# Cross-attention and a mixture of experts on one core: VectorE's order at the boundary of periods, the spread of inverse sums, and the last period's projections

**Profiler page.** One profiled execution on the slowest core, in us unless ns is written; L12 is line 12 of the kernel. 1 busy time (PEld: TensorE's weight loads), 2 busy tenths in 40 slices (PEclk: granted clock), 3 DMA queues, 4 the chain that ended last, 5 costly groups with the idle time before them and its releaser, 6 DMA issues.

```text
span 497.9 us, 9933 instructions
## 1 busy us (share of the span) xinstructions
PE 447.1 (90%) x3899; PEld 302.3 (61%) x3900; DVE 211.4 (42%) x599; ACT 143.2 (29%) x208; POOL 190.0 (38%) x328
## 2 busy tenths in 40 slices
PE   7998879888889889797949999999999999999995
PEld 3443324333334434242516889999999999899894
DVE  5877345647575576763732331131131131313211
ACT  1135526454455555456202210010110110111000
POOL 5753530946949571838183131111110111131212
PEclk9999979898999899898959999999999999999999
DMA  7999835433324342424115160250340430634000
GB/s 193 280 237 212 259 98 176 143 103 112 130 89 136 114 152 102 149 103 140 43 61 177 41 229 22 62 196 22 112 140 18 148 119 22 230 117 149 8 22 13
DMA packets 49957, 60.77 MB, mean 122 GB/s; under 512 B 4802, under 2 KB 40617, under 8 KB 49904
## 3 DMA queue, kind: packets, MB, share of 16 engines
q1 hardware_dynamic: 42224, 47.49, 31.4%
q0 software_dynamic: 3456, 7.35, 4.2%
q10 hardware_dynamic: 4224, 5.21, 3.5%
HBM read 31.79 MB, written 26.62 MB: 117 GB/s over the span
## 4 chain that ended last, share of the span: by engine, by line
PE 73%; DVE 10%; DMA 6%; issue 4%; ACT 2%; SPq 2%; POOL 1%; another core or an unknown queue 1%; ACTq 0%; DVEq 0%; POOLq 0%
PE tps L1799 11%; PE wk L1809 11%; PE tps L1819 11%; PE wk L1827 10%; PE wk L1611 5%; PE wk L1419 5%; PE tps L1532 4%; DMA sums<-shared 3%; PE wk L1560 3%; PE tps L1503 3%; PE nat L1837 2%; DVE rowmax L998 2%; ACT shared L760 2%; PE tps L1529 1%; DMA mask_u<-in_mask 1%
## 5 line engine op out<-in xcount | busy, mean ns | idle before, releaser
L721 POOL DMA_INDIRECT out_x<-attn_mem,dest x40 | 39.1, 977 | 184.8 <-DVE attn_mem L1322 182.1
L760 ACT ACTIVATE shared<-tps,mask_key 77x1024 f32<-77x1024 f32 x64 | 67.6, 1105 | 45.6 <-PE tps L1532 38.5
L1809 PE MATMUL wk<-w_sb,shared 128*128 128x256 f32 x256 | 57.7, 379 | 0.0
L1799 PE MATMUL tps<-shared,w_sb 128*128 128x256 f32 x256 | 56.6, 379 | 0.8 <-ACT shared L863 0.8
L1819 PEld LDWEIGHTS tps<-shared,w_sb 128*128 128x128 f32 x480 | 56.0, 192 | 0.8
L1819 PE MATMUL tps<-shared,w_sb 128*128 128x128 f32 x480 | 56.0, 275 | 0.0
L1827 PE MATMUL wk<-w_sb,shared 128*128 128x256 f32 x240 | 54.3, 379 | 0.0
L1799 PEld LDWEIGHTS tps<-shared,w_sb 128*128 128x128 f32 x256 | 48.6, 190 | 7.5 <-issue 1.0
L1809 PEld LDWEIGHTS wk<-w_sb,shared 128*128 128x128 f32 x256 | 48.0, 190 | 6.2
L1322 DVE SCALAR_TENSOR_TENSOR attn_mem<-wk,gate,x_sb 128x256 f32<-128x256 f32 x31 | 15.0, 484 | 78.9 <-PE wk L1827 41.7
L1827 PEld LDWEIGHTS wk<-w_sb,shared 128*128 128x128 f32 x240 | 44.5, 190 | 5.4
(11 more groups left out here) (217 smaller groups left out, 620.9 us busy)
## 6 DMA issues: line engine op xcount, KB each, us to landing
w_sb<-in_w SPq DMA_DIRECT2D x12, 1024.0 KB, 8.7
strips<-shared SPq DMA_DIRECT2D x28, 256.0 KB, 3.7
slot_rows<-zeros SPq DMA_DIRECT2D x1, 5340.0 KB, 32.8
x_sb<-slot_rows SPq DMA_DIRECT2D x7, 667.5 KB
x_sb<-in_x SPq DMA_DIRECT2D x8, 512.0 KB, 9.4
w_sb<-in_w ACTq DMA_DIRECT2D x4, 1024.0 KB, 7.3
out_x<-base SPq DMA_DIRECT2D x8, 512.0 KB
attn_mem<-strips SPq DMA_DIRECT2D x28, 128.0 KB
```

Source lines behind the costliest of these rows:

```text
L721: pool.indirect_dma_start(out_rows, bass.IndirectOffsetOnAxis(ap=dest[n % 2][:, c:c + 1], axis=0), y_sb[n % 2][:, c, :], None, bounds_chec ...
L760: act.activation(probsT[0:SK, r % 2, 2 * i:2 * i + 2, :], tps[0:SK, 2 * i:2 * i + 2, :], ACT.Exp, bias=mask_key[:, g // GPB:g // GPB + 1]) ...
L1799: last = pe.matmul(tps[:, quarter, f * two:(f + 1) * two], w1_sb[n % 2][:, k, at * P:(at + 1) * P], tT_slots[n % 2][:, k, 0:two], start=(k ...
L1809: last = pe.matmul(wk[(SC * n + c) % 2][:, 0:D], hidden[:, f, c * P:(c + 1) * P], w2_sb[n % 2][:, f, :], start=(f == 0), stop=(f == FC - 1))
```

**Old kernel.**

| | before |
|---|---|
| median of three runs | 504.43 us |
| the profiled execution's own time | 499.65 us |
| its span | 497.9 us |
| TensorE (PE) busy | 447.1 us, 90% |
| VectorE (DVE) busy | 211.4 us, 42% |
| ScalarE (ACT) busy | 143.2 us, 29% |
| GpSimd (POOL) busy | 190.0 us, 38% |
| stretch 262.00 to 497.90 us (experts): PE busy | 229.48 of 235.90 us |
| stretch 151.00 to 180.00 us (one period): PE busy | 25.61 of 29.00 us |

**Reference program.**

```python
def attention(query, key, value, key_padding_mask, ...):
    q, k, v = (split_heads(t, W, b) for ...)
    scores = jnp.einsum('bhqd,bhkd->bhqk', q, k) / jnp.sqrt(jnp.float32(D))
    scores = jnp.where(key_padding_mask[:, None, None, :], -jnp.inf, scores)
    probs = jax.nn.softmax(scores, axis=-1)
    attn = jnp.einsum('bhqk,bhkd->bhqd', probs, v)
    attn = attn.transpose(0, 2, 1, 3).reshape(B, Sq, E)
    return attn @ Wo.T + bo

def ffn(x, Wr, W1, W2):
    cap = int(CAP_FACTOR * B * S / E)
    probs = jax.nn.softmax(t @ Wr, axis=-1)
    idx, pmax = jnp.argmax(probs, axis=-1), jnp.max(probs, axis=-1)
    pos = jnp.sum(jnp.cumsum(onehot, axis=0) * onehot, axis=-1) - 1
    kept = pos < cap
    ein = disp.reshape(E, cap, D)
    h = jax.nn.relu(jnp.einsum('ecd,edf->ecf', ein, W1))
    eout = jnp.einsum('ecf,efd->ecd', h, W2).reshape(E * cap, D)
    comb = jnp.where(kept[:, None], eout[flat], t)
    return comb * factor[:, None]

x = x + attention(layernorm(x), ctx, ctx, mask, ...)
x = x + ffn(layernorm(x), Wr, W1, W2)
```

**Modification.** Four things are done. VectorE's statistics of the second layer norm are taken between the two residual additions and ahead of the logits, and the first moments of group c+4 move from the end of the period to its middle; their result mv1 gets two buffers. The gather of the last round's sums is issued by ScalarE instead of SyncE. The inverse sums go to memory in one store and come back in two broadcast loads in place of eight broadcasts out of SBUF. In the last full period (c = LAST - 1) VectorE normalises group r's attention ahead of the second batch of row maxima, and TensorE does the router and both projections one round sooner, with other PSUM banks and waits.

```diff
--- before.py
+++ after.py
@@ -111,6 +111,7 @@
 
 
         slots_dram = nc.dram_tensor("slot_rows", (E * CAP, ROW), F32, kind="Internal").ap()
+        rsum_dram = nc.dram_tensor("inverse_sums", (2, HALF, P), F32, kind="Internal").ap()
         strips_dram = nc.dram_tensor("strips", (2, ROUNDS, P, GT), F32, kind="Internal").ap()
 
 
@@ -173,7 +174,7 @@
         sums_nat = sb("sums_nat", [P, TPG, 4])
         base = sb("base", [P, TPG, D])
         bn1 = sb("bn1", [P, TPG, 6])
-        mv1 = sb("mv1", [P, TPG, 2])
+        mv1 = [sb(f"mv1_{i}", [P, TPG, 2]) for i in range(2)]
         bn2 = sb("bn2", [P, TPG, 6])
         mv2 = sb("mv2", [P, TPG, 2])
         var1, y1, yy1, rstd1 = (sb(f"ln1_{i}", [P, TPG]) for i in range(4))
@@ -267,7 +268,7 @@
 
         def projected(g, h):
             if g < LAST - 1:
-                return wk[1]
+                return wk[0] if (g, h) == (LAST - 2, 1) else wk[1]
             if g < LAST:
                 return tps[:, 3, :] if h else wk[1]
             return tps[:, h, :]
@@ -287,6 +288,7 @@
         strip_stored = [sem(f"strip_stored{r}") for r in range(ROUNDS)]
         packed = [sem(f"packed{i}") for i in range(2)]
         sums_loaded = sem("sums_loaded")
+        rsum_stored = sem("rsum_stored")
         recip_spread = sem("recip_spread")
         slots_zeroed = sem("slots_zeroed")
         rows_free = sem("rows_free")
@@ -409,7 +411,7 @@
         ATTN_W_LOADS = 7
         K_LOADS = 3
         V_LOADS = 2
-        SPREADS = 16 * KD * TPG
+        SPREADS = 16 * KD
 
         def group(g, j=0, n=TPG):
 
@@ -466,6 +468,7 @@
                              ).then_inc(sums_loaded, 16)
 
             def store_strips(g, r):
+                wait(sp, attnU_ready, ROUNDS * g + r + 1)
                 sp.dma_start(strips_dram[g % 2, r], attnU[:, r, :]).then_inc(strip_stored[r], 16)
 
             def pack_strips(g, r):
@@ -479,12 +482,12 @@
             def spread(g):
 
                 wait(sp, rsum_ready, g + 1)
+                sp.dma_start(rsum_dram[g % 2], rsum[:, :]).then_inc(rsum_stored, 16)
                 wait(sp, attn_ready, KD * g)
+                wait(sp, rsum_stored, 16 * (g + 1))
+                by_head = rsum_dram[g % 2].rearrange("(m h t) n -> m h (t n)", m=KD, t=TPG)
                 for m in range(KD):
-                    for t in range(TPG):
-                        sp.dma_start(recip[:, m, t * P:(t + 1) * P],
-                                     rsum[m * 32 + t:m * 32 + 32:TPG, None, :].broadcast_to([HH, DH, P])
-                                     ).then_inc(recip_spread, 16)
+                    sp.dma_start(recip[:, m, :], by_head[m][:, None, :].broadcast_to([HH, DH, GT])).then_inc(recip_spread, 16)
 
             def store_base(g):
                 wait(sp, base_ready, g + 2)
@@ -510,7 +513,8 @@
                     store_base(o - 1)
                 if has(c):
                     for k in range(ROUNDS):
-                        gather_sums(c, k)
+                        if k < ROUNDS - 1:
+                            gather_sums(c, k)
                         store_strips(c, k)
                         if k > 0:
                             pack_strips(c, k - 1)
@@ -567,7 +571,7 @@
             def first_rstd(g):
                 wait(pool, moments1, g + 1)
                 wait(pool, std1_ready, g)
-                inverse_std(var1, y1, yy1, rstd1, rstd1_step, mv1, 5 * g).then_inc(rstd1_ready, 1)
+                inverse_std(var1, y1, yy1, rstd1, rstd1_step, mv1[g % 2], 5 * g).then_inc(rstd1_ready, 1)
                 wait(pool, rstd1_ready, g + 1)
                 pool.tensor_tensor(std1[:, group(g)], var1[:, :], rstd1[:, :], ALU.mult).then_inc(std1_ready, 1)
 
@@ -576,7 +580,7 @@
 
                 wait(pool, xnT_ps, KD * g)
                 for j in range(TPG):
-                    last = pool.tensor_scalar(xn[:, j:j + 1, :], x_sb[:, group(g, j, 1), :], mv1[:, j, 0:1], rstd1[:, j:j + 1],
+                    last = pool.tensor_scalar(xn[:, j:j + 1, :], x_sb[:, group(g, j, 1), :], mv1[g % 2][:, j, 0:1], rstd1[:, j:j + 1],
                                               ALU.subtract, ALU.mult)
                 last.then_inc(xn_ready, 1)
 
@@ -767,6 +771,13 @@
                 wait(act, sums_loaded, 16 * ROUNDS * g)
                 act.copy(attnU[:, r, :], attn_bank(g, r)[:, :]).then_inc(attnU_ready, 1)
 
+            def gather_last_sums(g):
+                r = ROUNDS - 1
+                wait(act, attnU_ready, ROUNDS * (g + 1))
+                wait(act, rsum_ready, g)
+                act.dma_start(sums[16 * r:16 * (r + 1), :], attnU[DH:P:QUARTER, r, :].rearrange("p (t n) -> p t n", t=TPG)
+                              ).then_inc(sums_loaded, 16)
+
             def copy_back(m):
                 wait(act, attn_back_ps, m + 1)
                 act.copy(attnC[LAST % 2][:, m, :], nat[:, 1 - m, :]).then_inc(attn_back_ready, 1)
@@ -803,9 +814,11 @@
                     copy_attn(c, 0)
                     if has(a):
                         bias_query(a, 0)
+                    else:
+                        bias_logits(r)
                     exponentials(c, 2)
                     copy_attn(c, 1)
-                    if has(r):
+                    if has(r) and has(a):
                         bias_logits(r)
                     exponentials(c, 3)
                     if c < 2:
@@ -813,6 +826,7 @@
                     copy_attn(c, 2)
                     copy_maxT(n)
                     copy_attn(c, 3)
+                    gather_last_sums(c)
 
             pipeline(step)
             exponentials(LAST, 0)
@@ -966,13 +980,13 @@
 
             def first_moments(g):
                 wait(dve, x_loaded[g], 16)
-                wait(dve, xn_ready, g)
+                wait(dve, xn_ready, g - 1)
                 for j in range(TPG):
                     last = dve.bn_stats(bn1[:, j, :], x_sb[:, group(g, j, 1), :].rearrange("p a d -> p (a d)"))
                 last.then_inc(bn1_done, 1)
                 wait(dve, bn1_done, g + 1)
                 for j in range(TPG):
-                    last = dve.bn_aggr(mv1[:, j, :], bn1[:, j, :])
+                    last = dve.bn_aggr(mv1[g % 2][:, j, :], bn1[:, j, :])
                 last.then_inc(moments1, 1)
 
             def first_norm(g):
@@ -980,7 +994,7 @@
 
                 wait(dve, xnT_ps, KD * g)
                 for j in range(TPG):
-                    last = dve.tensor_scalar(xn[:, j:j + 1, :], x_sb[:, group(g, j, 1), :], mv1[:, j, 0:1], rstd1[:, j:j + 1],
+                    last = dve.tensor_scalar(xn[:, j:j + 1, :], x_sb[:, group(g, j, 1), :], mv1[g % 2][:, j, 0:1], rstd1[:, j:j + 1],
                                              ALU.subtract, ALU.mult)
                 last.then_inc(xn_ready, 1)
 
@@ -1019,7 +1033,7 @@
 
             def invert_sums(g):
                 wait(dve, sums_loaded, 16 * ROUNDS * (g + 1))
-                wait(dve, recip_spread, SPREADS * g)
+                wait(dve, rsum_stored, 16 * g)
                 dve.reciprocal(rsum[:, :], sums[:, :]).then_inc(rsum_ready, 1)
 
             def normalise_attn(g):
@@ -1168,7 +1182,6 @@
                     if c == 0:
                         first_norm(2)
                         copy_u(1)
-                        first_moments(3)
                     elif has(a):
                         copy_xnT(a)
                     if has(r):
@@ -1177,35 +1190,40 @@
                     if c == 0:
                         copy_xnT(a)
                     row_maxima(n, 0, 1)
+                    if c == 0:
+                        first_moments(3)
                     if has(o):
                         place(o)
+                    if has(a):
+                        copy_u(a)
+                    if c == LAST - 1:
+                        normalise_attn(r)
+                    row_maxima(n, 1, 0)
+                    row_maxima(n, 1, 1)
                     if c == 0:
                         first_norm(3)
-                    if has(a):
-                        copy_u(a)
-                    row_maxima(n, 1, 0)
-                    row_maxima(n, 1, 1)
-                    if has(r):
+                    if has(m):
+                        first_moments(m)
+                    if has(r) and c < LAST - 1:
                         normalise_attn(r)
+                    if c == LAST - 1:
+                        add_residual(r, 0)
                     row_maxima(n, 2, 0)
                     row_maxima(n, 2, 1)
-                    if has(r):
+                    if not has(r):
+                        keep_output_weights()
+                    elif c < LAST - 1:
                         add_residual(r, 0)
-                    else:
-                        keep_output_weights()
                     split_maxima(n)
                     if has(r):
+                        second_stats(r, 0)
                         add_residual(r, 1)
+                        second_stats(r, 1)
                         take_logits(r)
+                        choose(r)
```

(39 more changed lines are left out.)

**Effect.** The edit cost 2.6% of the run time.

The changed kernel takes 514.47 us (median of 10 runs, 510.54 to 518.28) against 501.16 us before in the same measurement. The ratio is 1.026, 95% interval 1.0217 to 1.0303: slower by 13 us, where 497.5 us was forecast.

A forecast was written before the change was run, and what follows sets the result against it. TensorE, busy 90% of the span, was taken to bound the kernel. Terms of minus 5.4, minus 1.2, minus 1.2 and plus 1 summed to minus 6.8 us of 504.43, so 497.6; predicted 497.5 us, range 490 to 504.

The forecast's parts named there:

- the term of minus 1.2 us: At the tail, one store and two spreads replace eight spreads: 6.4 us for 7.1, strips leave an issue sooner; minus 1.2.
- the term of plus 1 us: Last period: normalisation precedes two row maxima and may wait for the slower spread; routers and projections fill that wait; plus 1.
- The gain at the masked positions: At attention period boundaries, nearly all of TensorE's 6.4 us wait for masked positions gained, less 1 us: minus 5.4.
- the next wait: The wait that takes over once the one for masked positions goes; 1 us was taken off the gain for it.
- the 1.2 us: Gather of the last sums on ScalarE's queue spares two or three SyncE issues; 0.6 us at two boundaries, minus 1.2.
- The chance of slower, 0.05: Whole kernel: chance given to slower by over 2%, beside 0.75 for within 2% and 0.2 for faster by over 2%.
- The way to slower: Store, spread and gathers stuck behind weights hold VectorE's queue, some 3 us in two early and one last period; about 507.
- The starting point: Whole kernel: the median of 504.43 us from which the forecast's minus 6.8 us was taken.

**Why the prediction was wrong.**

**The main cause.** The spread of the inverse sums by way of memory made the kernel slower. With the eight direct broadcasts put back and all else as changed, the kernel took 501.99 us (ratio to before 1.0027, 0.9969 to 1.0084) in place of 514.47 us; with the spread by way of memory as the only change it took 512.69 us against 502.02 us (ratio 1.0215, 1.0131 to 1.03). The store has to land before the loads can be issued, and only then do the loads start: 9.4 us from the first issue to the last landing in the last full period, against 7.0 us for eight broadcasts in the same place. VectorE multiplies in a fixed order and stands still until the landing (18.2 us in all, 4.0 us before), and TensorE stands behind it: its waits for the normalised attention grew from 1.7 us to 18.6 us.

With the direct broadcasts only delayed, by four tiny copies ahead of them, and no memory traffic, the kernel took 507.72 us, where the kernel before took 502.43 us beside it; the ratio, which rests on three of the seven runs of the kernel before, is 1.0254 (1.0137 to 1.0372). So the late landing costs time by itself, 1.1% to 2.5%, and in the profiled executions it alone makes the whole loss at the end of the attention: from the first scores of the last group to the end the kernel took 279.2 us before, 282.2 us with the delay and 282.2 us with the spread by way of memory, and 279.0 to 279.1 us with unused traffic of the same kind. In the periods before that the unused traffic, which delayed nothing that VectorE waits for, cost something too. Its ratios are 1.0105 (1.0051 to 1.016) in the form in which SyncE also waited for the store, and 1.0136 (1.004 to 1.0231) in the form without that, where however the medians over all runs, 502.36 and 502.43 us, are equal. How large this second cost is, and what way it takes into TensorE's time, stays open.

**The step that failed: the spread was priced as a gain.** The prediction reckoned "eight issues and a landing are 7.1 us, three issues and two landings 6.4", and took 2.29 us, the landing of a 64 KB broadcast out of SBUF, for both new landings. Measured, the store took 3.62 us from issue until SyncE went on, and the second 256 KB load 5.11 us after that and one more issue. The sum is 9.4 us and not 6.4, and at the end of the attention, for which the forecast was made, it was 10.3 us; eight issues and a landing had been sized well (7.0 and 7.4 us measured). So the term of minus 1.2 us was wrong in its sign: plus 3.0 us at the end. Where transfers depend on each other, the time to land is paid once for each, and only issues were saved. The Trainium skill ("DMA: Bandwidth & Descriptors", section "Latency and other measured facts") counts a fixed cost of about 2 us for a DMA, most of it the receipt from the target memory, with HBM the slowest target. By that, as an estimate from the page's figure, two transfers would pay about 4 us. The traces agree that a small transfer pays a cost of its own, and show more of it, 3.62 us for a store of 32 KB; what part of it is the receipt no run here shows. The time isn't a constant of the transfer either. From the issue of the store to that of the first load behind it were 3.7 to 4.7 us in the changed kernel's seven places, where the store comes right behind two loads of strips, and 2.0 to 2.9 us where the same store stood unused behind the eight broadcasts. What makes the difference, the traffic ahead or something else, no run separates.

**The effect was only counted at the tail.** The prediction gave the spread minus 1.2 us at the tail, and its sum had nothing for the middle periods. In the kernel before VectorE hardly waited there, but it had little slack either. In the period c = 4 SyncE was through with issuing the last broadcast at 152.95 us; its landing, by the 2.29 us seen at the tail, is estimated at 155.2 us, and VectorE began to multiply at 155.14 us. In the periods c = 5 and 6 it is the same within 0.2 us, in c = 2 VectorE waited 0.88 us, and in c = 1 and 3 the slack by this estimate is 1.2 and 1.9 us. The kernel after has VectorE waiting 1.32, 2.59, 2.95 and 5.24 us in the periods c = 3 to 6 and 6.13 us at the tail, and TensorE behind it 2.84, 2.91, 0.89, 7.29 and 4.75 us. In c = 1 and 2 VectorE came later than the landing, and there was no such wait.

**The early projection of the last full period was called plus 1 us, since routers and projections would fill the wait.** They can't: the router is the very work that reads the normalised attention, so it waited 7.29 us, and the row maxima behind it in VectorE's order came late as well. That period took 33.0 us against 24.9 us before. Taking only this part back brought it to 27.0 us and the median to 510.91 us. Even with the direct broadcasts the router waited 3.78 us, and the period took 27.7 us with the early projection and 24.6 us without. So the term of plus 1 us measured about 3 us with the fast spread and 6 us with the slow one, in one execution each; in the medians over all runs the 3 us don't show (501.99 us with it, 502.01 us without).

**TensorE's clock was left out of the sum.** After the waits of 2.91 and 7.29 us the granted clock was 0.50 of 2.4 GHz, the level of 1.2 GHz, after the one of 2.84 us a mean of 0.62, and 32 projection matmuls took 3.06 to 3.64 us in place of 1.93 us: three such stretches are 1.1 + 1.7 + 1.7 = 4.5 us. The mean granted clock of the run fell from 0.965 to 0.943. The Trainium skill ("TensorE: Matmul & The Clock Gate", section "Part 1: The HAM clock gate (the "warmup" mystery)") says that the throttled state is the default and that activity releases it. The traces agree in what they show: 0.50 behind these waits, and 1.00 again in the second projection of the same periods.

**The gain at the masked positions was right as a mechanism and too large as a sum.** The wait was removed as forecast: 6.4 us became none. But the next wait was given 1 us, and it took 5.3 us: with VectorE's order and the gather alone changed, TensorE waited 13.7 us for row maxima where it had waited 8.4 us. The row maxima stand behind the inversion of the sums in VectorE's order, and VectorE, now through sooner, waited 20.9 us for the gathered sums where it had waited 13.9 us. Their arrival hangs on TensorE's last values and a gather of some 4 us. What was left is the 0.6% of the kernel with the order alone (ratio 0.9941, 0.9904 to 0.9977), about 3 us where 5.4 were forecast.

**The gather from ScalarE showed none of the 1.2 us.** The forecast supposed that two or three issues of SyncE stood ahead of it. In the kernel before SyncE issued the gather 0.2 us after ScalarE's copy ended (issue at 113.79 us, copy over at 113.58 us). On ScalarE's queue the late gathers took 4.30 to 4.57 us with order and gather alone changed, where SyncE's took 3.67 and 3.86 us before. The kernel with order and gather had the ratio 0.9957, that with the order alone 0.9941; a difference of 1.2 us, 0.2%, is below what their intervals can tell, so it is the trace that speaks against the term.

**The chance of slower, 0.05, was too small.** The way to slower was named (store and spread holding VectorE's in-order queue, 3 us a time), but taken for three periods and at 507 us; it held in four periods and at the tail, with the clock on top. The starting point was off as well: the forecast began at 504.43 us, the median of three runs, and the median of ten was 501.16 us. That is 3.3 us, and not why it failed.

**What to carry to other kernels.**

Price a detour through memory as a chain, store landing plus load landing, and not by the number of issues saved; then look in every period at how long the consumer now waits *after* the old landing, since a landing that the consumer meets just in time has no slack. When a wait is removed, work out when the next one's data arrives before booking the gain. And never fill an expected wait with work that reads the very data waited for.

**What the runs showed of the hardware that was not expected.**

The same wait can leave TensorE at the lower clock for very different times. The windows of the last full period of the kernel before and of the one with unused memory traffic behind the direct broadcasts (us, busy PE, PEld, DVE, ACT, POOL, granted clock, DMA share, GB/s):

```profile
193.81:218.72 24.91, 20.35 (x262) 8.34 (x259) 16.76 (x40) 12.11 (x15) 15.20 (x28) 0.93 0.38 126
```

```profile
199.11:227.11 28.00, 23.11 (x262) 9.35 (x259) 16.72 (x40) 12.10 (x15) 15.17 (x28) 0.82 0.43 134
```

Ahead of the third round of scores TensorE waited 2.12 us in the first and 2.08 us in the second. The first was at the higher clock again some 4 us later (granted clock 1.00 from 210.3 us on). The second ran its 32 projection matmuls in 3.46 us (0.52 from 216.0 to 221.6 us) and was at 1.00 again only with the fourth round, from 221.63 us on. That is 2.8 us more of busy time in one period, after waits that look alike. And a broadcast of 256 KB out of memory took over 5 us to land where eight of 64 KB out of SBUF, issued 0.6 us apart, were all in place 7.0 us after the first issue.
